# Part 3's routed steps right behind part 2's, dense steps last, and one turn of the weights by expert

## The chip, the cores and the metric

One core of a Trainium2 chip. The time is that of the device, in microseconds, of one execution; the median of three runs is shown, and one further execution was taken with the hardware profiler. Engines: TensorE (PE: matmuls and transposes, with PEld its weight loads), VectorE (DVE), ScalarE (ACT), GpSimd (POOL), SyncE (SP). SP, ACT and POOL each issue DMAs into a queue of their own: in the profile q1 is SP's, q10 ScalarE's, q0 GpSimd's. Sixteen DMA engines serve them.

## What is computed

A layer of three blocks on x (4 batches, 1024 tokens, 64 channels), all in float32; cut to what matters here:

```python
h = prelu((dg * (q @ k.T)) @ v @ Wo + bo)                # token mixing, dg: 1024 x 1024
h = h + ssm(layernorm(h))                                # a gated scan over 128 states
def ffn(x):                                              # x = layernorm(h); 16 experts, hidden 128
    probs = softmax(x @ gate_w + gate_b)
    top_probs, top_idx = top_k(probs, 2)                 # the two best experts of each token
    dispatch = one_hot(top_idx) * normalised(top_probs)  # 0 but for two experts
    hidden = silu(x @ w1[e]) * (x @ w2[e])               # for each expert e
    return sum over e of dispatch[e] * (hidden @ w3[e])
h = h + ffn(layernorm(h))
```

## The kernel before, in words

The tokens are cut into four *units* of 1024 rows (two batches by 512 tokens). Token mixing and the scan run unit by unit in *beats*: in every beat each engine takes, in its own order, the work that falls due. The table `BEAT` says at which beat behind the end of a unit's mixing a step is issued (first number; the second one is for the last unit, which has nothing behind it to run beside). A beat is only a place in an engine's own sequence: an engine that has nothing to wait for runs ahead.

The expert block is done in two ways. Units 0, 1 and 2 (*parts* 1, 2 and 3) are **routed**: GpSimd scatters the rows to slots in DRAM sorted by expert (`scatter`, 16 indirect DMAs a part), SP loads slots again (`load_slots`, 256 KB for a pair of steps), PE turns them into `acc` (`turn_slots`), and each *step* is a group of four blocks of 128 rows, each block with the weights of one expert: two hidden products (`hidden`), silu on ScalarE, the gated product on DVE (`gated`), and the result (`result`) into the one bank `turn`. ScalarE copies the results of a pair to one of `RES_BUFS = 2` buffers and stores them to DRAM on its own queue (`take_result`); GpSimd gathers them back (`gather`), and DVE adds them with their weights (`combine`). A group's first 16 blocks belong to experts in order, the others take their weights from DRAM (`load_weights`, by the number of the owner that DVE worked out).

The last unit is **dense**: all 16 experts on all rows, in 2 halves, so 32 steps (`hidden_dense`, `result_dense`). The weight of an expert for a row comes in through the second operand: `weighed[e] = x * dispatch[e]`. For that the weights by expert are turned (`turn_given`, PE; `take_given`, ScalarE copies them to `given_t`), stored (`store_given`, 2 DMAs of 32 KB), and loaded again, broadcast over 64 partitions, into the memory of `dg` (`spread_given`, 8 DMAs of 512 KB: `dg<-given` in the profile); DVE multiplies them by the turned rows `nT2` (`weigh`). Each half's sum is kept in PSUM, copied (`take_sum`), turned (`turn_sum`) and added (`add_sum`).

All 56 steps stand in one list, `ITEMS`, two steps to a *position*; `DENSE_RUNS` says how many dense steps stand ahead of part 1, 2, 3 and behind them. Before: parts 1 and 2 (positions 0 to 7, routed pairs 0 to 7), five dense pairs (8 to 12), part 3 (13 to 16, routed pairs 8 to 11), eleven dense pairs (17 to 27). A position has four *pieces*, the same numbers on every engine: PE does the hidden products in 0 and 1, the results of the position before in 2, the turn of the slots two routed pairs ahead in 3; `FFN_RATES` says how many pieces fall into each beat from beat 65 on, the others follow behind the last beat. DVE multiplies the weights of position i+1 in pieces 0 and 1 of position i, before that position's gated products. `COMBINE_AFTER` and `ADD_AT` are positions too.

What sets the order around the change: `load_slots(i)` waits until `turn_slots(i - SLOT_BUFS)` is done; SP issues in order load 0, 1, ... with `load_weights` between them as `WEIGHTS_AFTER` says, and behind load `GIVEN_AFTER` the given stores, behind load `SPREAD_AFTER` the spread. `take_result(i)` waits for the store of pair i-2, and PE's next `result` into the bank waits for `take_result`:

```python
def take_result(i):
    s.wait_ge(res_done, ROUTED_POS[2 * i + 1] + 1)
    if i >= RES_BUFS:
        s.wait_ge(stored[i % RES_BUFS], 16 * (i // RES_BUFS))
    s.activation(res[:, i % RES_BUFS]..., result_bank, ACT.Copy).then_inc(res_read, 1)
```

Turning x, and turning the weights in two halves, stood in piece 0 of positions 3, 5 and 6 (`X_PAIR`, `GIVEN_PAIRS`). A pair below is a routed pair unless it is called dense, and a store is named by its pair.

Of the kernel before, what the change touches and what calls it, by code (L numbers as in the profile page):

```python
# [9 lines left out]
ACT = mybir.ActivationFunctionType  # L10
# [4 lines left out]
P = 128  # L15
# [31 lines left out]
def part_and_group(n):  # L47
# [21 lines left out]


BEAT = {
    "relu": (0, 1), "sq1": (2, 2), "std1": (2, 4), "tanh_table": (4, 4), "turned": (5, 5), "tanh": (14, 7),
    "keep": (15, 12), "half": (21, 22), "sqrt_table": (14, 15), "sq2": (18, 18), "std2": (18, 18), "h": (20, 21),
    "center1": (3, 2), "turn": (6, 6), "d": (7, 6), "x": (8, 10), "b": (10, 12), "c": (13, 15), "out": (15, 16),
    "center2": (17, 17), "turn_h": (21, 17), "count": (24, 20), "owner_row": (27, 13), "prelu": (0, 1),
    "var1": (0, 2), "scale1": (5, 3), "xs": (9, 10), "bx": (10, 13), "scan0": (11, 15), "scan1": (12, 15),
    "read": (13, 15), "residual": (14, 16), "var2": (17, 18), "scale2": (18, 18), "logits": (19, 18),
    "mark0": (20, 19), "one0": (22, 19), "mark1": (22, 19), "one1": (23, 19), "place": (25, 27), "slots": (25, 28),
    "spread": (25, 28), "owners": (29, 34), "weights": (24, 24), "dispatch": (4, 26),
}  # L80

ROUTING = ("count", "owner_row", "place", "slots", "spread", "owners")
DENSE_WORK = ("dispatch",)
MIX_LAG = 1
MIX_BUFS = 3
PV_LAG = 3
# [1 line left out]
BEATS = UNITS * UB - 2 + PV_LAG + max(last for _, last in BEAT.values()) + 1  # L88
PROJ1_BEATS = {5: "V", 7: "K0", 8: "Q0", 9: "K1", 10: "Q1"}
GATE_W_BEAT = 12  # L90
SLOT_BUFS = 2
ACT_BUFS = 4

WEIGHTS_AFTER = (-2, -2, -2, -1, 0, 3, 3, 6, 7, 7, 9, 11)

GIVEN_AFTER = 9
SPREAD_AFTER = 9

X_PAIR = 3
GIVEN_PAIRS = (5, 6)  # L100
FFN_BEAT = 65

FFN_RATES = (1, 2, 1, 2, 1, 1, 0, 1, 0, 1, 1, 1, 2, 0, 1, 1, 1, 1, 2, 3, 0, 3, 0, 1)
POOL_ORDER = ("s0", "s1", "s2", "g0", "g1", "g2")
PIECES = 4
WEIGHT_BUFS = 8
# [4 lines left out]


LEAD = 2
DENSE_RUNS = (0, 0, 10, 22)

FIRST_TURN = 19


def items():
# [9 lines left out]
ITEMS = items()  # L129
ROUTED_POS = [ITEMS.index(("routed", g)) for g in range(ROUTED)]  # L130
DENSE_POS = [ITEMS.index(("dense", k)) for k in range(DENSE)]
COMBINE_AFTER = (13, 17, 20, 22, 24, 27)
WARM = 50
WARM2 = 20

# [27 lines left out]
def expert_pieces_at(m):  # L163
    k = m - FFN_BEAT
    if not 0 <= k < len(FFN_RATES):
        return []
    first = sum(FFN_RATES[:k])
    return [piece_at(i) for i in range(first, first + FFN_RATES[k])]

# [30 lines left out]
def build_layer(nc, xT, dgT, wqk, vecs, wssm, wgate, rows, wvo, wy, w12, w3, out):  # L200
    with ExitStack() as ctx:
        def sb(name, shape, dt=F32):
            return ctx.enter_context(nc.sbuf_tensor(name, shape, dt))
# [83 lines left out]
        res = sb("res", [P, RES_BUFS, 2 * GB, D])  # L287
        back_v = sb("back_v", [P, PARTS, UT, 2, D])

        nT2 = sb("nT2", [P, CW])  # L290
        dispatch = sb("dispatch", [P, 2, UT, NE])
        given_t = mixed[0:NE, 0]
        sum_t = sb("sum_t", [P, 2, CW // 2])

        weighed = dg[:, :, :, :].rearrange("p a j t -> p (a j) t")

# [75 lines left out]
        x_bank = side[:, 0, :]  # L372

        def given_bank(b):
            return side[0:NE, 1 - b, :]

        def turned_sum(c):
            return side[:, 1, 0:GB * D]
# [33 lines left out]
        def _(sp):  # L412
# [35 lines left out]

            def store_given():

                sp.wait_ge(given_done, BH)
                for b in range(BH):
                    sp.dma_start(given_dram[b], given_t[:, b, :]).then_inc(given_stored, 16)

# [127 lines left out]
        def _(s):  # L582
# [42 lines left out]
            def load_table(u, n, func):  # L625
                s.activation(spare[:, 4 * u + n:4 * u + n + 1], eps[:, :], func)
# [21 lines left out]
            def take_x(u):  # L648
                s.wait_ge(x_turned, 1)
                s.activation(nT2[:, :], x_bank, ACT.Copy).then_inc(nT2_done, 1)  # L650

            def take_given(b):
                s.wait_ge(given_turned, b + 1)
                s.activation(given_t[:, b, :], given_bank(b), ACT.Copy).then_inc(given_done, 1)

            def take_sum(c):
                s.wait_ge(res_done, DENSE_POS[(c + 1) * NE - 1] + 1)
# [28 lines left out]
            def expert_piece(i, piece):  # L686
                if piece == 0 and routed_pair(i + 1) is not None:
                    take_slots(routed_pair(i + 1))
                if piece in (1, 2) and 0 <= i < ALL_PAIRS:
                    silus(2 * i + piece - 1)  # L690
                if piece == 1 and i == X_PAIR:
                    take_x(DENSE_UNIT)
                if piece == 1 and i in GIVEN_PAIRS:
                    take_given(GIVEN_PAIRS.index(i))
                if piece == 3:
                    if routed_pair(i - 1) is not None:
                        take_result(routed_pair(i - 1))
                    if i in END_AT:
                        take_sum(END_AT.index(i))
# [9 lines left out]
            for m in range(BEATS):  # L709
                if m in PROJ1_BEATS and PROJ1_BEATS[m] != "V":  # L710
                    take_kq(1, PROJ1_BEATS[m])
                for u in due("h", m):
                    take_h(u)
                for u in due("sq2", m):
                    take_raw(u)
                    norm_squares(1, u)
                for u in due("std2", m):
                    norm_std(1, u)
                for u in due("relu", m):
                    relus(u)  # L720
                    if u == 0:
                        load_table(u, 1, ACT.Sqrt)
                for u in due("sq1", m):
                    norm_squares(0, u)
                for u in due("std1", m):
                    norm_std(0, u)
                for u in due("tanh_table", m):
                    load_table(u, 2, ACT.Tanh)
                for u in due("turned", m):
                    take_turned(u)  # L730
                for u in due("tanh", m):
                    take_d(u)
                for u in due("half", m):
                    half_tanhs(u)
                for u in due("keep", m):
                    take_keep(u)
                for u in due("sqrt_table", m):
                    load_table(u, 3, ACT.Sqrt)
                for n, piece in expert_pieces_at(m):
                    expert_piece(n, piece)  # L740

# [4 lines left out]
        def _(pe):  # L746
# [112 lines left out]
            def ssm_out(u):  # L859
                pe.wait_ge(read_done, u + 1)  # L860
                for b in range(BH):
                    mm = pe.matmul(side[rows_b(b), 0, :], wy_sb[:, :], read[:, b, :], start=True, stop=True)
                mm.then_inc(wy_done, 1)
# [115 lines left out]
                                   w, start=True, stop=True)  # L979
                mm.then_inc(res_done, 1)  # L980

            def turn_given(b):
                pe.wait_ge(dispatch_done, 1)
                if b == 0:
                    pe.wait_ge(h_done, UNITS)
                else:
                    pe.wait_ge(nT2_done, 1)
                for t in range(TT):
                    mm = pe.transpose(given_bank(b)[:, t * P:(t + 1) * P], dispatch[:, 0, t * BH + b, :], ident[:, :])
                mm.then_inc(given_turned, 1)  # L990

            def hidden_dense(p):
# [14 lines left out]
            def result_dense(p):  # L1007
                c, e = divmod(ITEMS[p][1], NE)
                if c == 0 and e == 0:
                    pe.wait_ge(given_done, BH)  # L1010
                if c == 1 and e == 0:
                    pe.wait_ge(sum_done, 1)
                pe.wait_ge(act_done, p + 1)
                for b in range(BH):
                    mm = pe.matmul(sum_bank[rows_b(b), :], w3_sb[:, e * D:(e + 1) * D], act[:, p % ACT_BUFS, b, :],  # L1015
                                   start=e == 0, stop=e == NE - 1)
                mm.then_inc(res_done, 1)
# [9 lines left out]
            def expert_piece(i, piece):  # L1027
                if piece in (0, 1) and 0 <= i < ALL_PAIRS:
                    p = 2 * i + piece
                    if ITEMS[p][0] == "routed":  # L1030
                        for q in range(PAIRS):
                            hidden(p, q)
                    else:
                        hidden_dense(p)
                if piece == 0 and i == X_PAIR:
                    turn_x(DENSE_UNIT)
                if piece == 0 and i in GIVEN_PAIRS:
                    turn_given(GIVEN_PAIRS.index(i))
                if piece == 2 and 1 <= i <= ALL_PAIRS:
                    for p in (2 * i - 2, 2 * i - 1):  # L1040
                        (result if ITEMS[p][0] == "routed" else result_dense)(p)
                if piece == 3:
                    if routed_pair(i + 2) is not None:
                        turn_slots(routed_pair(i + 2))
                    if i in TURN_AT:
                        turn_sum(TURN_AT.index(i))
# [16 lines left out]
            for m in range(BEATS):  # L1063
# [33 lines left out]
                    product_c(u)  # L1097
                for u in due("out", m):
                    ssm_out(u)
                for n, piece in expert_pieces_at(m):  # L1100
                    expert_piece(n, piece)

# [316 lines left out]
```

## Time and profile before

| | |
|---|---|
| median of three runs | 260.6 us (256.89, 260.6, 261.01) |
| the profiled execution | 255.62 us, of which 253.9 are its span (first to last instruction) |
| PE busy | 229.4 us (90%) |
| DVE / ACT / POOL busy | 161.2 us (63%) / 113.8 us (45%) / 99.2 us (39%) |
| moved by DMA | 29.74 MB |

The profile is of one execution. Busy time is summed over the span; the views of a stretch (windows, timeline) tell where an engine stood, the chain of waits which work ended last at each moment and what released it. A line number is one of the kernel printed above. Times within the span are counted from its first instruction.

### The profile page before, as it was taken

The page shows a single profiled execution, that of the slowest core. Times are in us where ns is not written, and L with a number is a line of the kernel's source. Part 1 is how long each engine was busy: PE and PEld are TensorE (multiplying, and loading weights), DVE is VectorE, ACT ScalarE, POOL GpSimd, SP SyncE. Part 2 cuts the span into 40 slices and gives each one's busy share as a digit, 9 for nine tenths or more (in the row PEclk, how much of TensorE's full clock was granted, in tenths as well). Part 3 has the DMA queues.
Part 4 walks back from the last instruction along what each step waited for, and adds up shares of the span by engine and source line. Part 5 has one row for each costly group of instructions (what it writes and reads, how often), then busy time and mean ns, then how long its engine had stood idle before and what let it go on. Part 6 is the DMA issues. An engine that isn't in the chain of part 4 may idle for free.

```text
span 253.9 us, 4651 instructions
## 1 busy us (share of the span) xinstructions
PE 229.4 (90%) x1645; PEld 137.6 (54%) x1645; DVE 161.2 (63%) x286; ACT 113.8 (45%) x259; POOL 99.2 (39%) x119
## 2 busy tenths in 40 slices
PE   8999999999988999787598899993599999999994
PEld 8635233324422253223467589883476699766661
DVE  0265155598699959996679566420667627867663
ACT  2221307712764067703968586452034454443341
POOL 6000000000004775087736772177800677267720
PEclk9999999999999999999979999999599999999999
DMA  5999993000000132103432427669998543512301
GB/s 152 340 364 388 295 199 86 0 0 1 4 0 10 35 119 87 41 21 103 116 95 65 110 51 174 151 157 236 219 237 195 123 98 80 123 33 49 70 16 41
DMA packets 45990, 29.74 MB, mean 117 GB/s; under 512 B 32688, under 2 KB 41072, under 8 KB 45456
## 3 DMA queue, kind: packets, MB, share of 16 engines
q1 hardware_dynamic: 30416, 23.15, 34.6%
q10 hardware_dynamic: 12480, 3.15, 5.8%
q0 software_dynamic: 3072, 3.15, 5.0%
q8 instruction: 13, 0.21, 0.3%
q14 instruction: 9, 0.07, 0.1%
HBM read 20.46 MB, written 8.98 MB: 116 GB/s over the span
## 4 chain that ended last, share of the span: by engine, by line
PE 62%; DVE 20%; ACT 6%; issue 6%; DMA 4%; SPq 0%; ACTq 0%; POOL 0%; DVEq 0%; POOLq 0%
PE ring L1003 13%; PE ring L961 8%; PE turn L978 8%; PE side L1015 6%; PE ring L792 6%; DVE mixed L1131 6%; PE acc L806 5%; PE side L833 4%; ACT squares L611 3%; DMA dg<-given 3%; PE ring L749 3%; PE side L765 2%; DVE drive L1164 2%; DVE drive L1158 2%; DVE state L1173 1%
## 5 line engine op out<-in xcount | busy, mean ns | idle before, releaser
L559 POOL DMA_INDIRECT slots<-n,slot_i x48 | 48.2, 1003 | 100.2 <-DVE slot_i L1238 86.5
L569 POOL DMA_INDIRECT back_v<-results,slot_i x48 | 47.2, 983 | 41.7 <-DMA results<-res 28.0
L1265 DVE TENSOR_TENSOR act<-ring,silu 128x512 f32<-128x512 f32 x56 | 38.2, 689 | 31.1 <-ACT silu L674 30.3
L674 ACT ACTIVATE silu<-ring 128x512 f32<-128x512 f32 x56 | 33.3, 597 | 38.7 <-PE ring L1003 31.2
L1131 DVE TENSOR_TENSOR mixed<-ring,dg 128x1024 f32<-128x1024 f32 x32 | 38.5, 1215 | 6.8 <-PE ring L792 6.8
L806 PE MATMUL acc<-mixed,v 128*64 128x512 f32 x128 | 33.9, 615 | 0.2
L792 PE MATMUL ring<-kq 64*128 64x512 f32 x128 | 33.6, 622 | 0.1
L1003 PE MATMUL ring<-nT,w_sb 64*128 64x256 f32 x128 | 21.8, 419 | 6.9 <-DVE act L1265 6.9
L978 PE MATMUL turn<-w_sb,act 128*128 128x64 f32 (+1 forms) x192 | 24.0, 278 | 0.0
L978 PEld LDWEIGHTS turn<-w_sb,act 128*128 128x128 f32 x192 | 22.4, 192 | 2.2 <-issue 1.0
L833 PE MATMUL side<-nT,wssm_sb 64*128 64x512 f32 x64 | 18.5, 656 | 5.5 <-DVE drive L1158 2.9
L792 PEld LDWEIGHTS ring<-kq 64*128 64x128 f32 x128 | 10.6, 185 | 17.7 <-issue 15.1
L1003 PE MATMUL ring<-dg,w_sb 64*128 64x256 f32 x128 | 20.1, 392 | 0.0
L595 ACT ACTIVATE hT<-acc,vec 128x512 f32<-128x512 f32 x4 | 2.7, 687 | 36.0 <-PE acc L806 36.0
L1003 PEld LDWEIGHTS ring<-nT,w_sb 64*128 64x128 f32 x128 | 11.6, 194 | 12.1 <-DVE dg L1278 7.0
L1015 PE MATMUL side<-act,w_sb 128*64 128x256 f32 x128 | 17.3, 392 | 0.0
L806 PEld LDWEIGHTS acc<-mixed,v 128*64 128x64 f32 x128 | 6.6, 135 | 18.4 <-issue 9.1
L1278 DVE TENSOR_TENSOR dg<-dg,nT 128x512 f32<-128x512 f32 x16 | 10.3, 683 | 9.3 <-DMA dg<-given 9.3
L1003 PEld LDWEIGHTS ring<-dg,w_sb 64*128 64x128 f32 x128 | 13.1, 196 | 1.6
L961 PEld LDWEIGHTS ring<-slots_t,w_sb 64*128 64x128 f32 x192 | 12.2, 197 | 2.4 <-issue 2.1
L961 PE MATMUL ring<-slots_t,w_shared 64*128 64x128 f32 x192 | 13.1, 281 | 0.4 <-DVE act L1265 0.4
L961 PE MATMUL ring<-slots_t,w_sb 64*128 64x128 f32 x192 | 13.2, 286 | 0.0
(147 smaller groups left out, 293.7 us busy)
## 6 DMA issues: line engine op xcount, KB each, us to landing
dg<-dgT SPq DMA_DIRECT2D x8, 512.0 KB, 8.8
dg<-given SPq DMA_DIRECT2D x8, 512.0 KB, 12.2
slots<-zeros SPq DMA_DIRECT2D x3, 1024.0 KB, 13.3
w_shared<-w SPq DMA_DIRECT2D x48, 64.0 KB, 2.4
slots<-slots SPq DMA_DIRECT2D x12, 256.0 KB
results<-res ACTq DMA_DIRECT2D x12, 256.0 KB
w_sb<-w SPq DMA_DIRECT2D x2, 1024.0 KB, 14.3
xs<-xT SPq DMA_DIRECT2D x4, 256.0 KB, 7.1
```

The source lines that it names most:

```text
L559: pool.indirect_dma_start(out=slots_dram[r], out_offset=bass.IndirectOffsetOnAxis(ap=slot_i[:, r, k, i:i + 1], axis=0), in_=n2[:, u % 2, i ...
L569: pool.indirect_dma_start(out=back_v[:, r, i, k, :], out_offset=None, in_=results_dram[r], in_offset=bass.IndirectOffsetOnAxis(ap=slot_i[: ...
L674: s.activation(silu[:, n % 2], hidden_banks(n)[:, :, 0:PAIRS * P], ACT.Silu).then_inc(silu_done, 1)
L792: mm = pe.matmul(ring[:, 2 * (step % 2) + b, :], kq[rows_b(b), hh, 0, j * P:(j + 1) * P], kq[rows_b(b), hh, 1, th * CW:(th + 1) * CW], sta ...
L806: mm = pe.matmul(acc[rows_b(b), :], v[:, u // 2, j, b, :], mixed[:, step % MIX_BUFS, b, :], start=j == 0, stop=j == JT - 1)
L833: mm = pe.matmul(side[:, b, :], wssm_sb[rows_b(b), col:col + CH], nT[rows_b(b), :], start=True, stop=True)
L961: mm = pe.matmul(hidden_banks(p)[:, b, c:c + P], w[:, part * HID:(part + 1) * HID], slots_t[rows_b(b), n // 2 % 2, n % 2 * PAIRS + q, :], ...
L978: mm = pe.matmul(result_bank[:, (n % 2 * GB + k) * D:(n % 2 * GB + k + 1) * D], act[:, p % ACT_BUFS, k % 2, k // 2 * P:(k // 2 + 1) * P], ...
L1003: mm = pe.matmul(hidden_banks(p)[:, b, part * PAIRS * P:(part + 1) * PAIRS * P], w12_sb[rows_b(b), e, part * HID:(part + 1) * HID], x, sta ...
L1015: mm = pe.matmul(sum_bank[rows_b(b), :], w3_sb[:, e * D:(e + 1) * D], act[:, p % ACT_BUFS, b, :], start=e == 0, stop=e == NE - 1)
L1131: dve.tensor_tensor(mixed[:, step % MIX_BUFS], ring[:, r:r + 2, :], dg[:, u % 2, j, :].unsqueeze(1).broadcast_to([P, BH, CW]), ALU.mult).t ...
L1265: dve.tensor_tensor(act[:, n % ACT_BUFS], hidden_banks(n)[:, :, PAIRS * P:2 * PAIRS * P], silu[:, n % 2], ALU.mult).then_inc(act_done, 1)
```

## The change

The list becomes parts 1, 2 and 3 (positions 0 to 11), then all 16 dense pairs (12 to 27): `DENSE_RUNS`. There are four slot buffers for two; their room comes from `nT2`, now laid over `squares`, and `sum_t`, now over `n1`. The dense unit's x is turned and its weights by expert are turned at beats of their own (`x_turn`, `x_taken`, `given_turn`, `given_taken`): the weights in one piece, eight transposes into both banks of `side`, then one copy. The given stores and the spread stand behind slot load 11, the last, in place of load 9. With two slot buffers load 9 waited for the turn of pair 7, and with four load 11 waits for the same. `BEAT`, `FFN_RATES`, `WEIGHTS_AFTER`, `COMBINE_AFTER` and `FIRST_TURN` have other numbers. In the engines' sequences these give: PE takes the turn and the first product of a unit's norm (`turn`, `d`) one score step earlier; DVE takes `bx` and the first scan behind the next mix, and `owners` behind the last mix; the last unit's steps shift by some places among the pieces of positions -1 to 4; `take_h` of the last unit comes later.

```diff
 BEAT = {
...
-    "center1": (3, 2), "turn": (6, 6), "d": (7, 6), "x": (8, 10), "b": (10, 12), "c": (13, 15), "out": (15, 16),
-    "center2": (17, 17), "turn_h": (21, 17), "count": (24, 20), "owner_row": (27, 13), "prelu": (0, 1),
-    "var1": (0, 2), "scale1": (5, 3), "xs": (9, 10), "bx": (10, 13), "scan0": (11, 15), "scan1": (12, 15),
...
-    "spread": (25, 28), "owners": (29, 34), "weights": (24, 24), "dispatch": (4, 26),
+    "center1": (3, 4), "turn": (5, 6), "d": (6, 7), "x": (8, 8), "b": (10, 12), "c": (13, 15), "out": (15, 16),
+    "center2": (17, 17), "turn_h": (21, 18), "count": (24, 21), "owner_row": (28, 14), "prelu": (0, 0),
+    "var1": (0, 2), "scale1": (4, 3), "xs": (9, 9), "bx": (12, 13), "scan0": (13, 14), "scan1": (13, 14),
...
+    "spread": (25, 29), "owners": (30, 41), "weights": (24, 23), "dispatch": (1, 29), "x_turn": (5, 22),
+    "x_taken": (1, 23), "given_turn": (3, 23), "given_taken": (7, 24),
 }
-SLOT_BUFS = 2
+SLOT_BUFS = 4
-WEIGHTS_AFTER = (-2, -2, -2, -1, 0, 3, 3, 6, 7, 7, 9, 11)
-GIVEN_AFTER = 9
-SPREAD_AFTER = 9
-X_PAIR = 3
-GIVEN_PAIRS = (5, 6)
+WEIGHTS_AFTER = (-2, -2, -2, -1, 0, 2, 3, 4, 5, 6, 9, 9)
+GIVEN_AFTER = 11
+SPREAD_AFTER = 11
-FFN_RATES = (1, 2, 1, 2, 1, 1, 0, 1, 0, 1, 1, 1, 2, 0, 1, 1, 1, 1, 2, 3, 0, 3, 0, 1)
+FFN_RATES = (1, 2, 1, 2, 1, 1, 0, 1, 0, 1, 1, 1, 1, 0, 1, 3, 1, 1, 2, 2, 1, 2, 1, 1)
-DENSE_RUNS = (0, 0, 10, 22)
-FIRST_TURN = 19
+DENSE_RUNS = (0, 0, 0, 32)
+FIRST_TURN = 22
-COMBINE_AFTER = (13, 17, 20, 22, 24, 27)
+COMBINE_AFTER = (12, 16, 19, 23, 25, 26)
...
-        nT2 = sb("nT2", [P, CW])
+        nT2 = squares[:, :, :].rearrange("p i d -> p (i d)")
-        sum_t = sb("sum_t", [P, 2, CW // 2])
+        sum_t = n1[:, :, :].rearrange("p (c i) d -> p c (i d)", c=2)
...
-            def take_given(b):
-                s.wait_ge(given_turned, b + 1)
-                s.activation(given_t[:, b, :], given_bank(b), ACT.Copy).then_inc(given_done, 1)
+            def take_given(u):
+                s.wait_ge(given_turned, 1)
+                s.activation(given_t[:, :, :], side[0:NE, :, :], ACT.Copy).then_inc(given_done, 1)
...
-            def turn_given(b):
+            def turn_given(u):
+
                 pe.wait_ge(dispatch_done, 1)
-                if b == 0:
-                    pe.wait_ge(h_done, UNITS)
-                else:
-                    pe.wait_ge(nT2_done, 1)
-                for t in range(TT):
-                    mm = pe.transpose(given_bank(b)[:, t * P:(t + 1) * P], dispatch[:, 0, t * BH + b, :], ident[:, :])
+                pe.wait_ge(nT2_done, 1)
+                pe.wait_ge(h_done, u + 1)
+                for b in range(BH):
+                    for t in range(TT):
+                        mm = pe.transpose(given_bank(b)[:, t * P:(t + 1) * P], dispatch[:, 0, t * BH + b, :], ident[:, :])
                 mm.then_inc(given_turned, 1)
```

## Rows read from the trace of the kernel before

**Rows 1.** The page's 40 slices: granted TensorE clock in tenths.

```profile
PEclk9999999999999999999979999999599999999999
```

**Rows 2.** Windows: stretch, its length, busy by engine, clock, DMA share, GB/s.

```profile
174.00:181.00 7.00, 0.27 (x2) 0.30 (x4) 2.31 (x4) 0.51 (x1) 5.48 (x6) 0.77 1.01 216
181.00:184.50 3.50, 3.50 (x17) 2.49 (x16) 2.07 (x4) 0.60 (x1) 2.84 (x3) 0.50 1.01 223
```

**Rows 3.** Chain of waits: start, us, engine, tile; a routed pair, a given turn.

```profile
155.87 1.99 PE ring L961 x32
157.85 1.93 PE turn L978 x16
159.78 0.44 PE acc L924 x4
...
161.31 0.54 PE side L989 x4
```

**Rows 4.** Chain of waits: the hole, dense pairs, the last results.

```profile
171.71 6.96 DMA dg<-given
...
180.73 3.78 PE ring L1003 x16
...
186.49 1.93 PE ring L1003 x16
188.42 1.01 PE side L1015 x8
...
247.83 2.10 PE side L1015 x16
```

**Rows 5.** Timeline, 153 to 175 us: start, us, engine, line, operation, out<-in.

```profile
153.16 0.95 POOL L559 DMA_INDIRECT slots<-n,slot_i  x1 [0.30 <-issue]
...
164.70 0.61 PE L924 MATMUL acc<-ident,slots 128*128 128x128 f32 x4
...
167.59 0.80 SPq L453 DMA_DIRECT2D given<-mixed  x2
...
170.62 0.37 ACTq L683 DMA_DIRECT2D results<-res  x1
...
171.20 5.37 SPq L461 DMA_DIRECT2D dg<-given  x8
...
171.87 2.00 PE L978 MATMUL turn<-w_sb,act 128*128 x16
...
174.54 0.40 ACTq L683 DMA_DIRECT2D results<-res  x1
```

**Rows 6.** DMA queues, 171.4 to 172.6 us: packets, MB, share of 16 engines.

```profile
q10 hardware_dynamic: 854, 0.22, 84.3%
```

**Rows 7.** DMA queues, 173.4 to 181 us.

```profile
q1 hardware_dynamic: 245, 1.61, 95.1%
```

**Rows 8.** DMA queues, 181 to 192.8 us.

```profile
q1 hardware_dynamic: 360, 2.36, 85.9%
...
q10 hardware_dynamic: 362, 0.09, 5.9%
```

**Rows 9.** DMA queues, 193.2 to 197 us.

```profile
q10 hardware_dynamic: 1661, 0.42, 50.4%
```

**Rows 10.** Timeline: the last store of part 2, the first call of gather 1.

```profile
187.16 0.37 ACTq L683 DMA_DIRECT2D results<-res  x1
...
197.50 0.94 POOL L569 DMA_INDIRECT back_v<-results,slot_i  x1 [13.05 <-DMA results<-res]
```

**Rows 11.** Waits of PE: who for whom, us in total, times, longest.

```profile
PE side L833 <- ACT tnh L637: 1.8, 3, 0.8
```

**Rows 12.** Timeline of DVE: a combine and the gated products behind it.

```profile
225.21 0.68 DVE L1305 TENSOR_TENSOR back_v<-back_v,weight 128x512 f32<-128x512 f32 x1
...
226.73 1.51 DVE L1265 TENSOR_TENSOR act<-ring,silu 128x512 f32<-128x512 f32 x2
```

**Rows 13.** The page's groups: the weighs; count, busy, mean ns, idle before.

```profile
L1278 DVE TENSOR_TENSOR dg<-dg,nT 128x512 f32<-128x512 f32 x16 | 10.3, 683 | 9.3 <-DMA dg<-given 9.3
```

More of the change, by code:

```diff
@@ L71 @@
 BEAT = {
-    "relu": (0, 1), "sq1": (2, 2), "std1": (2, 4), "tanh_table": (4, 4), "turned": (5, 5), "tanh": (14, 7),
-    "keep": (15, 12), "half": (21, 22), "sqrt_table": (14, 15), "sq2": (18, 18), "std2": (18, 18), "h": (20, 21),
-    "center1": (3, 2), "turn": (6, 6), "d": (7, 6), "x": (8, 10), "b": (10, 12), "c": (13, 15), "out": (15, 16),
-    "center2": (17, 17), "turn_h": (21, 17), "count": (24, 20), "owner_row": (27, 13), "prelu": (0, 1),
-    "var1": (0, 2), "scale1": (5, 3), "xs": (9, 10), "bx": (10, 13), "scan0": (11, 15), "scan1": (12, 15),
-    "read": (13, 15), "residual": (14, 16), "var2": (17, 18), "scale2": (18, 18), "logits": (19, 18),
-    "mark0": (20, 19), "one0": (22, 19), "mark1": (22, 19), "one1": (23, 19), "place": (25, 27), "slots": (25, 28),
-    "spread": (25, 28), "owners": (29, 34), "weights": (24, 24), "dispatch": (4, 26),
+    "relu": (0, 0), "sq1": (1, 3), "std1": (1, 4), "tanh_table": (2, 5), "turned": (5, 5), "tanh": (10, 6),
+    "keep": (15, 13), "half": (21, 22), "sqrt_table": (15, 14), "sq2": (17, 18), "std2": (17, 18), "h": (21, 23),
+    "center1": (3, 4), "turn": (5, 6), "d": (6, 7), "x": (8, 8), "b": (10, 12), "c": (13, 15), "out": (15, 16),
+    "center2": (17, 17), "turn_h": (21, 18), "count": (24, 21), "owner_row": (28, 14), "prelu": (0, 0),
+    "var1": (0, 2), "scale1": (4, 3), "xs": (9, 9), "bx": (12, 13), "scan0": (13, 14), "scan1": (13, 14),
+    "read": (13, 16), "residual": (14, 16), "var2": (17, 18), "scale2": (18, 19), "logits": (19, 19),
+    "mark0": (20, 19), "one0": (23, 20), "mark1": (23, 21), "one1": (23, 21), "place": (25, 24), "slots": (25, 28),
+    "spread": (25, 29), "owners": (30, 41), "weights": (24, 23), "dispatch": (1, 29), "x_turn": (5, 22),
+    "x_taken": (1, 23), "given_turn": (3, 23), "given_taken": (7, 24),
 }
 ROUTING = ("count", "owner_row", "place", "slots", "spread", "owners")
-DENSE_WORK = ("dispatch",)
+DENSE_WORK = ("dispatch", "x_turn", "x_taken", "given_turn", "given_taken")
 MIX_LAG = 1
@@ L374, in given_bank @@
         def given_bank(b):
-            return side[0:NE, 1 - b, :]
+            return side[0:NE, b, :]
         def turned_sum(c):
@@ L449, in store_given @@
             def store_given():
-                sp.wait_ge(given_done, BH)
+                sp.wait_ge(given_done, 1)
                 for b in range(BH):
@@ L690, in expert_piece @@
                     silus(2 * i + piece - 1)
[L691 to L694, printed above, removed]
                 if piece == 3:
@@ L738, in _ @@
                     load_table(u, 3, ACT.Sqrt)
+                for u in due("x_taken", m):
+                    take_x(u)
+                for u in due("given_taken", m):
+                    take_given(u)
                 for n, piece in expert_pieces_at(m):
@@ L1034, in expert_piece @@
                         hidden_dense(p)
[L1035 to L1038, printed above, removed]
                 if piece == 2 and 1 <= i <= ALL_PAIRS:
@@ L1099, in _ @@
                     ssm_out(u)
+                for u in due("x_turn", m):
+                    turn_x(u)
+                for u in due("given_turn", m):
+                    turn_given(u)
                 for n, piece in expert_pieces_at(m):
```

2 lines of the change are left out of this document (1 added, 1 removed).

## The prediction

> **What bounds the kernel now.** I read the page's slices first: PE is busy nine tenths of the span (the table above), at the upper clock nearly throughout, and the one deep fall of PEclk is at two thirds of the span [rows 1]. The windows put it at 174 to 184.5 us: PE does 0.27 us of work in seven, then 3.5 us at a granted clock of 0.50, the lower level (1.2 GHz; elsewhere 2.4) [rows 2]. The chain of waits says what the hole waits for: the first spread load `dg<-given`, 6.96 us from its issue, which the first dense step needs [rows 4]; it is issued when the turned weights are stored [rows 5]. The last PE work before the hole ends at 173.87 [rows 5] and the first dense product starts at 180.73: 6.86 us idle. That product takes 3.78 us against 1.93 for the same 16 matmuls later: 1.85 lost to the lower clock [rows 4]. So the hole costs 8.7 us. On both sides of it PE sets the pace: a routed pair is 1.99 + 1.93 + 0.44 = 4.36 us [rows 3], a dense pair 1.93 + 1.01 = 2.94 [rows 4]. A new order leaves PE's work as it is, so 8.7 is about all that it can gain.
>
> **The change, part by part.** *Order of the pairs.* Routed pairs 8 to 11 (part 3) follow pair 7 at once, and the first dense product comes four routed pairs, some 17.4 us, later. Part 3's slots can be there: its last scatter is issued at 153.16 [rows 5], and their first turn, at position 6, comes at about 170. The spread is issued at the same place as before (behind a slot load that waits for the turn of pair 7), so the first dense step finds its rows landed and the hole goes: -8.7.
>
> *What the spread now runs beside.* This is the term that decides. Eight spread DMAs of 512 KB are issued from 171.20 on [rows 5]. Their packets fill q1 until about 193: 245 packets of 6.6 KB in 173.4 to 181, 95% of the DMA engines' time. In that stretch there is no line for q10 at all, though a result store (ScalarE's queue, q10) was issued at 174.54 [rows 5, 7]. From 181 to 192.8 q10 gets one small packet for each spread packet, 362 against 360 [rows 8]; a store has 1024 rows of 256 B. So the store of 174.54 and the next, of 187.16, drain only behind the spread: 1661 packets in 193.2 to 197 [rows 9], and gather 1 starts at 197.50, 13 us late [rows 10]. The first of the two took some 20 us. Before, nobody needed it: dense pairs follow, which store nothing. After, pairs 8 to 11 produce results all through the spread, and there are still two `res` buffers. `take_result(i)` on ScalarE waits for store i-2; behind it in ScalarE's queue stand the next silus, and PE's next `result` waits for it too, for it writes the same PSUM bank.
>
> Which store is caught: let T be the end of the turn of pair 7, 165.3 before. After, SP issues the last slot load at T, the two given stores 0.5 later (the weights are turned at about 160, well ahead), and the spread 3.6 us behind the first of these, as before (167.59 to 171.20) [rows 5]: at T+4.1, or T+5 if they queue behind that slot load. In 171.4 to 172.6 q1 has no line yet [rows 6]: its packets come 1.45 us or so behind the issue, so at T+5.6 to T+6.5. Store 5 is issued 0.67 behind pair 5's results (as 174.54 is behind 173.87), at T + 1.99 + 1.93 + 0.7 = T+4.6; before, most of its packets, 854, ran 0.8 to 2 us behind its issue at 170.62 [rows 5, 6]; so here from T+5.5 to T+7.2. Before, it was nearly through when the spread's packets came; after, the two start together, and I take it that store 5 is caught.
>
> Price. T itself: 165.3, plus 0.54 for the second given turn, which is now ahead of it [rows 3], plus 0.5 from the main loop (below): 166.3. The spread runs from 172.3 for 20.6 us as before, to 192.9; store 5 lands at about 193.7, and its buffer is refilled at 194.3. PE, unhindered, ends the hidden products of pair 9 at T + 3 x 4.36 + 1.99 and 0.5 of small gaps, 181.9, and then stands at pair 8's results: 12.4 us. Behind so long a pause the clock is at the lower level again, as before: 1.85. Together +14.3. If store 5 slips through, store 6 is caught, and PE stands one pair later, from 186.2 to 194.5, with 0.3 behind it on silus: 8.6 + 1.85 = +10.5. Later stores add nothing: once the spread is out, two drain in under 4 us [rows 9]. The lower bound is no wait: that needs a store within about 8 us, for take_result(8) comes two pairs (8.7 us) behind take_result(6); undisturbed, it is about 3 [rows 5, 6].
>
> The Trainium skill ("DMA: Bandwidth & Descriptors", section "Queues, rings and completion order") says that each DMA engine serves its queues in turn, a whole packet of some 9 to 17 descriptors at a time; a store of 64 rows per engine would then need four to seven turns. The trace shows one row per turn, and for seven microseconds none; by the rule the change would end as the rival "fair turns" below.
>
> *Four slot buffers.* They let the last slot loads leave before the spread, so part 3 is not held at its input. Nothing else: 0, hidden behind the routed products; the names laid over `squares` and `n1` add no instruction.
>
> *Weights turned in one piece.* The same eight transposes, and one copy of 16x1024 for two of 16x512. PE stands at `turn_given` for DVE's dispatch, which comes behind the tenth gated product; behind PE wait the turn of pair 6 and pair 5. From the tenth hidden product on, PE has a turn and a routed result of its own first, about 2.4 us [rows 3]; a silu, a gated product (0.75 [rows 12]) and the small dispatch steps come to about as much. Wait: 0 to 0.6, I take 0.
>
> *Beats of the main loop.* PE takes `turn` and `d` ahead of a score step and stands for `scale1` there, but later in the unit it waits for the tanh anyway (1.8 us in three units) [rows 11]. On DVE `bx` moves behind a mix and `owners` ahead of `residual`, with DVE nearly full. I get 0.2 us a unit, three units: +0.5; bounds -1 (half of that wait gone) and +1.5 (0.5 a unit).
>
> *Combines.* They fall at positions 12, 16, 19, 23, 25 and 26. At 16 a combine (1.5, from 225.21 to 226.73) meets two weighs of 0.68 and two gated products: 4.4 us of DVE in a dense pair of 2.94. A combine alone was just hidden [rows 12, 13]. I take +0.9, bounds 0 and 1.4. Gathers 1 and 2 take some 20 us each (16 calls of 0.94 and their gaps [rows 10]), so the last ends near 237, and position 26 comes at about 249. The end (sum, turn, add, store: 4 us from 249.93 [rows 4]) stays.
>
> **Sum** from the span of 253.9: -8.7 + 0.5 + 0.9 = 246.6 without the store wait. With store 5 caught: 246.6 + 14.3 = 260.9; with store 6: 257.1. The profiled execution took 255.62 for its span, 1.7 more: 262.6 and 258.8. The three runs shown are 1.3, 5.0 and 5.4 above it; I add 2.9, the mean of all four executions less the profiled one: 265.5.
>
> **Rivals.**
> *Caught at store 5* (my forecast): 7.0 us, 2.7% slower than the profiled execution. For it: the missing packets [rows 7] and the common start at about T+5.6. Against: half a microsecond decides.
> *Caught at store 6*: 3.2 us, 1.2% slower, no change that can be told. It decides if the spread's packets come some 1.5 us later against store 5 than I reckon, if the given stores land late, say.
> *Fair turns*, the case on the faster side: the stores land in about 3 us even beside the spread, PE never waits: 246.6 + 1.7 = 248.3, 2.9% faster. The point is a landing of 8 us. The last store before landed in 10.2 (187.16 to about 197.4 [rows 10]); with that for all of them take_result(8) and (10) come 2 us late each, the pairs 3.5 in all: 251.8, 1.5% faster. For it: that store, and the equal counts [rows 8]. Against: the store of 174.54, which needed twice as long.
> *The change does not do what it says*: the first dense step still waits for its rows. They would have to land 10 us later behind their issue than they did; almost no chance.
>
> **How the numbers follow.** About 2% (5.1 us) can be told from no change. Store 5: 0.50; store 6: 0.30; fair turns: 0.15; anything else: 0.05. The terms are good to some 2.5 us, so three quarters of the first case are over 2% slower (0.38), a fifth of the second (0.06): slower 0.45. Most of fair turns is faster: 0.13. The rest is same: 0.42. The likeliest case alone gives 260 to 270, from the profiled execution's scale to the median's (5.0 higher) with the errors. The range of 8 in 10 takes in store 6 and the slow end of fair turns: 252 to 270.
>
> **What would show it.** Right: no idle ahead of the first dense product; PE idle of 8 to 12 us between 181 and 195, ended by ScalarE's copy of a result; no q10 packets for some seven microseconds behind the spread's start; a second stretch at clock 0.50 behind the pause. Wrong: routed pairs at 4.4 us each all through the spread and the first dense product near 192; then the stores got through, and the time is near 248 to 252. Step by step: T near 166.3 (else the main loop moved), the spread's issue at T+4 to T+5, DVE some 0.9 late at position 16.

## The result: 1.5% slower, by a pause at the stores of part 3

The changed kernel takes 261.82 us in the median of ten runs (260.66 to 265.08), the kernel before 259.04 in ten runs beside it (256.61 to 261.01). The ratio of 1.0145, with a 95% interval of [1.0091, 1.0198], is that of the means of the runs in the faster state, 261.77 and 258.04, with one run after and three before left out as slow. So the change is slower, clear of the noise, but by less than the 2% that the prediction takes as what can be told from no change. The profiled executions stand further apart: 262.02 us for a span of 260.3 after, 255.62 for 253.9 before, which is below all ten runs of the kernel before.

The hole at the first dense step is gone, as forecast, and a larger one stands ten microseconds later. Two lines of the page after, the 40 slices of PE's busy share and of the granted clock, and the group of the copies of results on ScalarE (count, busy, mean ns, then its idle time and what ended most of it):

```profile
PE   8999998999898998787799999999208999899994
...
PEclk9999999999999999999689999999855899999998
...
L678 ACT ACTIVATE res<-turn 128x512 f32<-128x512 f32 x12 | 7.1, 595 | 26.9 <-DMA results<-res 15.3
```

Before, PEclk had one 5, at slice 29 [rows 1]; now PE is nearly idle in slices 29 and 30, and the clock stands at 5 in 30 and 31. The chain of waits after (start, us, engine, tile) names the cause:

```profile
173.55 21.96 DMA results<-res
...
196.24 3.68 PE turn L976 x16
199.92 3.72 PE ring L959 x32
203.64 2.25 PE turn L976 x16
205.89 1.93 PE ring L1001 x16
```

The store of pair 6 takes 21.96 us from issue to landing. ScalarE's copy of pair 8's results needs its buffer, and PE, with pair 9's results next, needs the PSUM bank that this copy empties. The first dense product follows at once at 205.89, at full speed. PE's waits after (total, times, longest) give the prices:

```profile
PE turn L976 <- ACT res L678: 12.2, 1, 12.2
...
PE acc L922 <- DMA slots<-slots: 1.9, 1, 1.9
...
PE ring L1001 <- DVE act L1263: 0.9, 1, 0.9
...
PE side L987 <- DVE dispatch L1270: 0.6, 1, 0.6
```

The windows after (columns as in [rows 2]) show the running stretch beside the spread, the pause, and the slow clock behind it:

```profile
174.00:181.00 7.00, 7.00 (x89) 6.59 (x87) 2.72 (x4) 3.96 (x7) 5.17 (x7) 1.00 1.03 220
181.00:194.00 13.00, 3.03 (x42) 2.67 (x41) 0.04 (x1) 0.00 (x0) 1.79 (x2) 0.74 1.03 221
196.00:205.00 9.00, 8.76 (x58) 8.41 (x58) 3.87 (x7) 3.56 (x7) 6.14 (x7) 0.54 0.38 78
```

The first is where the old hole was [rows 2]: PE is now busy in all seven microseconds. In 196 to 205 it is at the lower level: 3.68 for 1.93, 3.72 for 1.99 and 2.25 for 1.93 make 3.8 us lost.

What came when, from the timeline after (SP's and ScalarE's issues, and the turn of pair 7 on PE):

```profile
160.04 5.81 SPq L483 DMA_DIRECT2D w_shared<-w  x8
164.01 0.61 PE L922 MATMUL acc<-ident,slots 128*128 128x128 f32 x4
165.90 1.31 SPq L468 DMA_DIRECT2D slots<-slots  x2
167.25 1.60 SPq L451 DMA_DIRECT2D given<-mixed  x2
169.20 0.37 ACTq L681 DMA_DIRECT2D results<-res  x1
171.51 5.39 SPq L459 DMA_DIRECT2D dg<-given  x8
173.55 0.39 ACTq L681 DMA_DIRECT2D results<-res  x1
177.91 0.37 ACTq L681 DMA_DIRECT2D results<-res  x1
```

The turn of pair 7 ends at 164.62 (T). The spread starts at 171.51, T+6.9, 2.3 us behind store 5 (169.20). Store 5 gets through; store 6 (173.55) meets the spread's packets. The DMA queues after, of 173.5 to 180 us (packets, MB, share of 16 engines), and then of 194 to 195:

```profile
q1 hardware_dynamic: 209, 1.43, 97.6%
...
q10 hardware_dynamic: 25, 0.01, 0.8%
...
q10 hardware_dynamic: 995, 0.25, 113.7%
```

In six and a half microseconds the stores' queue moves 25 of the 1024 rows of store 6; when the spread is out, 995 rows of stores 6 and 7 go in one microsecond.

### The profile page after: what moved, and what is told of

Same layout as the page of the kernel before. It is cut to its first block, busy times and chain, and to the rows that moved or that the text cites. A ratio compares the mean times of both kernels' runs of the same rounds, so it can differ in the third digit from the quotient of the medians.

```text
span 260.3 us, 4649 instructions
## 1 busy us (share of the span) xinstructions
PE 229.0 (88%) x1645; PEld 141.2 (54%) x1645; DVE 160.9 (62%) x286; ACT 113.2 (43%) x258; POOL 98.7 (38%) x119
## 3 DMA queue, kind: packets, MB, share of 16 engines
HBM read 20.46 MB, written 8.98 MB: 113 GB/s over the span
## 4 chain that ended last, share of the span: by engine, by line
PE 53%; DVE 22%; issue 10%; DMA 8%; ACT 6%; POOL 0%; DVEq 0%; ACTq 0%; POOLq 0%
PE ring L1001 11%; DMA results<-res 8%; PE turn L976 6%; PE ring L790 6%; PE ring L959 6%; PE side L1013 5%; PE acc L804 5%; DVE mixed L1129 5%; PE ring L747 3%; ACT squares L609 2%; PE side L763 2%; DVE state L1171 2%; PE side L831 2%; DVE drive L1162 2%; DVE act L1263 2%
## 5 line engine op out<-in xcount | busy, mean ns | idle before, releaser
L557 POOL DMA_INDIRECT slots<-n,slot_i x48 | 47.2, 982 | 101.9 <-DVE slot_i L1236 88.2
L976 PE MATMUL turn<-w_sb,act 128*128 128x64 f32 (+1 forms) x192 | 25.9, 292 | 12.2 <-ACT res L678 12.2
L804 PE MATMUL acc<-mixed,v 128*64 128x512 f32 x128 | 32.8, 611 | 0.2
L976 PEld LDWEIGHTS turn<-w_sb,act 128*128 128x128 f32 x192 | 24.3, 206 | 14.4 <-ACT res L678 12.4
L1001 PE MATMUL ring<-squares,w_sb 64*128 64x256 f32 x128 | 20.9, 402 | 0.9 <-DVE act L1263 0.9
L1001 PE MATMUL ring<-dg,w_sb 64*128 64x256 f32 x128 | 19.2, 376 | 0.0
L678 ACT ACTIVATE res<-turn 128x512 f32<-128x512 f32 x12 | 7.1, 595 | 26.9 <-DMA results<-res 15.3
L1001 PEld LDWEIGHTS ring<-squares,w_sb 64*128 64x128 f32 x128 | 11.1, 186 | 6.9 <-issue 3.4
L959 PE MATMUL ring<-slots_t,w_shared 64*128 64x128 f32 x192 | 14.3, 305 | 0.0
L959 PEld LDWEIGHTS ring<-slots_t,w_shared 64*128 64x128 f32 x192 | 12.9, 211 | 1.8 <-issue 1.7
```

Source lines behind the costliest of these rows:

```text
L557: pool.indirect_dma_start(out=slots_dram[r], out_offset=bass.IndirectOffsetOnAxis(ap=slot_i[:, r, k, i:i + 1], axis=0), in_=n2[:, u % 2, i ...
L804: mm = pe.matmul(acc[rows_b(b), :], v[:, u // 2, j, b, :], mixed[:, step % MIX_BUFS, b, :], start=j == 0, stop=j == JT - 1)
L959: mm = pe.matmul(hidden_banks(p)[:, b, c:c + P], w[:, part * HID:(part + 1) * HID], slots_t[rows_b(b), n // 2 % 2, n % 2 * PAIRS + q, :], ...
L976: mm = pe.matmul(result_bank[:, (n % 2 * GB + k) * D:(n % 2 * GB + k + 1) * D], act[:, p % ACT_BUFS, k % 2, k // 2 * P:(k // 2 + 1) * P], ...
L1001: mm = pe.matmul(hidden_banks(p)[:, b, part * PAIRS * P:(part + 1) * PAIRS * P], w12_sb[rows_b(b), e, part * HID:(part + 1) * HID], x, sta ...
```

## The experiments

Two theories stood at the start. *S*: a store's 256-byte rows are held behind the spread's 8 KB rows, and with two buffers PE pays. *D*: the DMA engines are simply full (their share is 1.03 in the windows), so any order that brings the same bytes costs the same. A third, *Q*, was that the pause belongs to the new order and would stand without the spread too. Where no ratio is given, the time is of one execution; beside these runs the kernel before took 255.5 to 262.0 us, so what such a run shows is read from its chain and its waits more than from its total.

**A quarter of the spread.** Only the first two of the spread's eight DMAs are issued, so three quarters of the dense steps work with rows that were not refreshed.

```diff
-                    for i in range(GIVEN_LOADS):
-                        spread_given(i)
+                    spread_given(0)
...
-                dve.wait_ge(ld_given[e // (NE // GIVEN_LOADS)], 16 * BH)
+                dve.wait_ge(ld_given[0], 16 * BH)
```

> The changed kernel, but of the four quarters of the spread only the first (two DMAs of 512 KB) is issued; the others are left out, so the dense steps of experts 4 to 15 multiply what lies in that memory. Theory S (the result stores of ScalarE's queue stand behind the spread's rows, and with two buffers the copy of pair 8's results waits for store 6): the spread's rows are out some 5 us behind their start at 173, store 6 of 173.55 lands by about 179, before it is needed at 181.6. The 12.2 us pause at pair 8's results goes, and with it the slow clock behind it (3.7 + 3.7 + 2.25 us of PE work for 5.9): 260.3 - 12.2 - 3.8 = 244.3 us of span. Rival Q (the pause comes from two buffers being too few at this pace, or from slots or weights, whatever the spread does): a pause of several us stays at the same place, span above 250.

Measured: 245.54 us, span 243.8. PE waits nowhere for a result; in the chain of this kernel routed pairs follow each other through the whole stretch:

```profile
185.56 1.99 PE ring L958 x32
187.54 1.93 PE turn L975 x16
189.47 1.93 PE ring L1000 x16
```

So the spread makes the pause, *Q* falls, and pause and slow clock together are worth 16.5 us of span (260.3 less 243.8).

**Rows of 1 KB in the spread.** The same bytes in sixteen DMAs instead of eight, each row an eighth as long; `weigh` then waits for twice as many landings, which the lines below do not show.

```diff
...
                 for b in range(BH):
-                    sp.dma_start(weighed[rows_b(b), e, :],
-                                 given_dram[b, e, :].unsqueeze(0).broadcast_to([D, NE // GIVEN_LOADS, CW])).then_inc(ld_given[i], 16)
+                    for c in range(2):
+                        t = slice(c * CW // 2, (c + 1) * CW // 2)
+                        sp.dma_start(weighed[rows_b(b), e, t],
+                                     given_dram[b, e, t].unsqueeze(0).broadcast_to([D, NE // GIVEN_LOADS, CW // 2])).then_inc(ld_given[i], 16)
...
```

> The changed kernel with the same 4 MB spread in rows of 1 KB instead of 8 KB: each of the eight DMAs is split in two by columns, 16 DMAs of 256 KB. Theory S (one row of a store per row of the spread, in turn): a spread row now holds a DMA engine about an eighth as long, so the 64 rows that a store has on each engine need some 4 to 6 us beside it; the store of pair 6 lands within 8 us, PE does not pause at pair 8's results, span about 245 to 247, 5 to 6% under the changed kernel and some 3% under the kernel before. Sixteen issues take SP about 10 us instead of 5.4; the first dense step at about 192 still finds its rows. Rival D (the DMA engines are simply full: a store waits for bandwidth, and the spread's size counts, not its rows): the store lands only when the 4 MB are through, the pause stays near 12 us and the span near 260.

Measured: 251.86 us, ratio 0.9749 [0.9634, 0.9863] against the kernel before in the same call; span 250.6, some 4 us more than expected. From the chain of this kernel (its lines stand two further down), and its waits of PE:

```profile
177.94 12.52 DMA results<-res
...
191.28 3.67 PE turn L978 x16
194.95 3.18 PE ring L1003 x16
```

```profile
PE turn L978 <- ACT res L680: 3.3, 1, 3.3
```

Store 6 is through by 179.5, while the spread still runs; store 7 is caught, for 12.52 us, and PE stands 3.3 instead of 12.2. The pause shrinks at equal bytes, which speaks against *D*. That the row length does it is not shown: the sixteen issues also take SP 13.79 us (about 10 expected) where the eight took 5.39, so less of the spread stands in the queue ahead of store 6, and this run does not tell the two apart. Nor do the stores get their turns evenly: q10 moves 776 packets in 175 to 178 us, none in 180 to 182, 635 in 184 to 186. Why it comes in bursts stays open.

**Four result buffers,** laid over a tile that is free by then.

```diff
-RES_BUFS = 2
+RES_BUFS = 4
...
-        res = sb("res", [P, RES_BUFS, 2 * GB, D])
+        res = xs[:, :, :].rearrange("p h (k n d) -> p (h k) n d", n=2 * GB, d=D)
```

> The changed kernel with four result buffers instead of two (they lie over xs, which is free by then). Theory S: store 6 still lands only at about 195.5, some 22 us behind its issue, but it is pair 10's copy that needs it, at about 190 with no pause ahead of it: PE stands once, 2 to 3 us, at pair 11's results (from about 193.6 to 196.2), with little or no slow clock: span 246 to 248. Rival Q (something else than the buffers holds PE here): the pause at pair 8's results stays, span near 260.

Measured: 255.39 us, span 253.7: a miss by 6 to 8 us. No copy waits for a buffer any more, yet PE stands, for something new. Timeline of ScalarE, then the waits of PE, in this kernel:

```profile
181.97 0.37 ACTq L681 DMA_DIRECT2D results<-xs  x1
...
186.74 8.98 ACTq L681 DMA_DIRECT2D results<-xs  x1
195.82 1.08 ACT L672 ACTIVATE silu<-ring 128x512 f32<-128x512 f32 x2 [9.11 <-issue]
```

```profile
PE ring L1001 <- DVE act L1263: 8.2, 2, 7.3
```

With three stores (173.26, 177.62, 181.97) still in the queue, the issue of the fourth takes 8.98 us on ScalarE where the others take 0.37 to 0.41; by its end 2,866 q10 packets have gone (173 to 195.7 us), where three stores make 3,120. The silus behind it are late, then DVE, then PE (7.3 us). More buffers move the wait from the buffer to the queue.

**The last weights earlier,** so that SP's list is free for the given stores sooner. This moves only the spread's start, by about 2 us against store 5.

```diff
-WEIGHTS_AFTER = (-2, -2, -2, -1, 0, 2, 3, 4, 5, 6, 9, 9)
+WEIGHTS_AFTER = (-2, -2, -2, -1, 0, 2, 3, 4, 5, 6, 7, 7)
```

> The changed kernel with the last two loads of weights (eight DMAs, 5.8 us of SP's queue at 160 to 165.9) put ahead of the slot load that waits for the last scatter, so that the given stores and the spread leave earlier: the spread at 169.0 to 169.7 (T + 4.1 to 5, T = 164.6) instead of 171.5. This is the order of times that my forecast reckoned with. Theory S, with store 5 issued at 169.2: its rows start with the spread's, it is caught, and PE stands one pair earlier, at pair 7 plus one (result of pair 8 waits for the copy of pair 7): from about 179.9 to 193.5, 13 to 14 us; a pair more is left behind it, so the span is about 261 to 262, one to two us over the changed kernel. If store 5 slips through: PE stands at the same place as now, but the spread ends 2 us earlier, span about 258.

Measured: 260.32 us, span 258.6. From the timeline of this kernel:

```profile
168.83 0.37 ACTq L681 DMA_DIRECT2D results<-res  x1
169.26 5.23 SPq L459 DMA_DIRECT2D dg<-given  x8
173.19 0.37 ACTq L681 DMA_DIRECT2D results<-res  x1
193.82 0.60 ACT L678 ACTIVATE res<-turn 128x512 f32<-128x512 f32 x1 [13.87 <-DMA results<-res]
```

The second of the two cases expected is what happened. Store 5 is issued only 0.43 us ahead of the spread and still gets through: 913 q10 packets in 169 to 171 us and 127 in 171 to 173, while the spread's first packets come in 171 to 173. So store 6 is the one caught, and PE stands 10.6. That is the race on which my forecast turned.

**The spread paced by the stores.** SP issues the second, third and fourth quarter of the spread only when the stores of pairs 6, 8 and 9 have landed. Bytes, rows and order of the pairs stay.

```diff
+SPREAD_PACE = (None, 6, 8, 9)
...
                 sp.wait_ge(given_stored, 16 * BH)
+                if SPREAD_PACE[i] is not None:
+                    sp.wait_ge(stored[SPREAD_PACE[i] % RES_BUFS], 16 * (SPREAD_PACE[i] // RES_BUFS + 1))
```

> The changed kernel, but SP issues the second, third and fourth quarter of the spread only when the stores of pairs 6, 8 and 9 have landed; the first goes out as now at 171.5. Theory S: each quarter (1 MB, 5.3 us) holds a store at most until its own end: store 6, issued at 173.5, lands by about 179.5 and not at 195.5, store 7 and 8 a few us behind their issue, all ahead of the copies that need them (181.6, 186, 190.3). No PE pause at a result, no second stretch at 1.2 GHz. The last quarter lands at about 200, position 15 needs it at about 202. Span 260.3 - 12.2 - 3.8 = 244.3, to 246 if the last quarter is late; 4 to 5% under the kernel before. Rival D (the store waits for bandwidth as such, or the pause has another source): 250 or more.

Measured: 246.16 us in the median of four runs (245.56 to 246.88), ratio 0.9593 [0.9545, 0.9641] against the kernel before, span 244.9. The chain, and PE's wait, in this kernel (lines three further down):

```profile
173.46 9.25 DMA results<-res
...
183.42 8.24 DMA results<-res
...
192.48 1.99 PE turn L979 x16
194.47 1.93 PE ring L1004 x16
```

```profile
PE turn L979 <- ACT res L681: 0.7, 1, 0.7
```

A store beside one quarter still needs 8 to 9 us, somewhat over the 6 that I expected, which two buffers and pairs of 4.36 us just bear: PE stands 0.7, and nothing behind it runs slow. The spread's issue now stretches over 21.82 us (from 172.59), and still ends ahead of the dense steps that need it. *D* falls as it was put: the same bytes cost PE 0.7 us instead of 12.2. They do take longer: the spread's last 8 KB rows go at about 203 us, where they went at about 194 in the changed kernel, and the stores use the gaps. This version beats both kernels.

**Results in rows of 2 KB.** Slots and results lie in DRAM by partition, so a store has 128 rows instead of 1024; it takes five small DVE steps more per part ahead of the scatter. The lines below show the store; the slot loads and the DVE steps change too.

```diff
...
-                s.dma_start(results_dram[r][g * GB * P:(g + 2) * GB * P, :]
-                            .rearrange("(n p) d -> p n d", p=P), res[:, i % RES_BUFS]).then_inc(stored[i % RES_BUFS], 16)
+                s.dma_start(results_dram[r].rearrange("(p n) d -> p n d", p=P)[:, g * GB:(g + 2) * GB, :],
+                            res[:, i % RES_BUFS]).then_inc(stored[i % RES_BUFS], 16)
...
```

> The changed kernel with its spread as it is, but the slots of a part lie in DRAM by partition (address = 32 times the row within a block, plus the block), so that a store and a slot load move 2 KB rows, 128 of them, in place of 1024 rows of 256 B. Four more small steps of DVE per part work out the address, about 0.2 us each, ahead of each scatter. Theory S (row for row against the spread's 8 KB rows, behind some 6 us without any): a store has 8 rows per DMA engine, about 4.5 us, so it lands some 11 us behind its issue and not 22: PE stands 1 us or so at pair 8's results and 1 to 3 us in all, span 246 to 249. Also, three stores in the queue no longer fill it. Rival D: the bytes are the same, so the pause is the same 12 us and the span about 261.

Measured: 254.17 us, span 252.4: 3.4 us above the span expected. From its chain:

```profile
176.66 13.01 DMA results<-res
...
192.76 3.34 PE ring L960 x32
```

An eighth of the rows lands in 13.01 us, where 11 were expected, and PE stands 3.3. Two parts can be told apart: q10 has no packet for the first 6.2 us behind the store's issue (176.66 to 182.8), as it had none for 4.5 in the changed kernel; then one goes for each of the spread's (135 of q10 beside 135 of q1 in 182.8 to 188). The added steps push the routing back as well: PE's waits for `drive` are 5.6 us where they were 3.0, and store 6 is issued 3.1 us later than in the changed kernel. So fewer rows shorten the second part of the landing here, not the first.

**The old order of the pairs,** with every other edit kept.

```diff
-DENSE_RUNS = (0, 0, 0, 32)
+DENSE_RUNS = (0, 0, 10, 22)
-FIRST_TURN = 22
+FIRST_TURN = 19
-COMBINE_AFTER = (12, 16, 19, 23, 25, 26)
+COMBINE_AFTER = (13, 17, 20, 22, 24, 27)
```

> The changed kernel with the order of the pairs put back (five dense pairs between part 2 and part 3, the combines and the turn of the first half's sum at their old positions); beats, four slot buffers, the weights turned in one piece and the place of the spread behind the last slot load stay. Theory S: stores of parts 1 and 2 are out before anybody needs their buffers, so no pause at a result; the hole at the first dense step is back and, with the spread issued 6.9 us behind the turn of pair 7 (5.9 before), about 1 us longer: 7 to 9 us idle and 1.9 us of slow clock; the rest of the change is worth the 1.2 us that the changed kernel is ahead at the turn of pair 7. Span 253 to 255. If the beats or the four buffers made the changed kernel slow, and not the order, the span is near 260.

Measured: 259.04 us, span 257.3, above both the kernel before and the 253 to 255 expected. No store is waited for; the hole at the first dense step is back, and larger. Its chain, from part 3's scatter to the first dense product, with SP's slot and weight loads between 157.6 and 166 left out:

```profile
153.07 4.53 DMA slots<-n,slot_i
...
166.03 2.69 SPq L451
...
168.78 3.21 DMA given<-mixed
172.00 0.47 SPq L459
...
172.52 9.33 DMA dg<-given
...
183.91 3.78 PE ring L1001 x16
```

The hole depends on when the spread leaves, and this chain says what that hangs on now: SP stands for part 3's scatter, then issues weights, slot loads and the given stores before the spread. PE stands 12.2 where it stood 6.86. Of the 5.4 us more, 0.8 is the spread's later issue (172.00 for 171.20), 2.4 the longer landing of its first load (9.33 for 6.96 [rows 4]), and 2.2 PE itself, which is done with its work ahead of the hole at 171.7 instead of 173.87. By these single executions the edits other than the order cost 3.4 us of span (257.3 less 253.9), and the order adds 3.0 to that (260.3); but seven runs of the kernel before, taken beside this one, have spans of 253.8 to 260.3, so this split is not firm.

This run also shows a store that starts with the spread and is not caught. The last store of part 2 is issued at 172.34, 0.34 us behind the spread's first issue. It moves no row before 176, while 52 of the spread's rows go (one of the eight DMAs has 64), and then all its rows in 176 to 178.5 (1,040 q10 packets, the number of a whole store, beside 68 of q1). So a store is not held merely because the spread has started. How much of the spread stands ahead of it in the queue may decide; no run here varies that alone.

## Why the prediction was right, and where it was not

The forecast was 265.5 us within 252 to 270, 260.9 for the span; it came out at 261.8 and 260.3. That the span agrees to 0.6 us is luck: it is the price of one case (*store 5*, held the likeliest) at the place of another. The *store 6* rival is what happened, and errors in other terms happened to make up the difference.

*The hole at the first dense step, -8.7*: right that it goes. No idle ahead of 205.89, no slow product there.

*Which store is caught*: wrong, and this is the step that failed. I had the spread leave at T+4.1 to T+5, and set store 5's packets against the spread's with half a microsecond between. The spread left at T+6.9. The waits of SP after show why: the first slot load of part 3 stood 8.8 us for its scatter, and the eight weight loads of the new WEIGHTS_AFTER, 5.81 us, stood behind it in SP's list, ahead of the given stores: these left at T+2.6 instead of T+0.5, and the spread 4.3 behind them instead of 3.6. I had looked at each in the diff and placed neither on SP's queue: "as before" was carried over to a list whose order had changed. The line (total, times, longest):

```profile
SPq L468 <- DMA slots<-n,slot_i: 11.0, 2, 8.8
```

Where those weights go earlier, the spread does leave at T+5.0 and store 5 at T+4.6, as I had them; but the spread's packets came some 1.7 us behind their issue, not 1.45, and store 5 was through. And the run with the old order shows a store issued 0.34 us behind the spread's first issue whose rows are all out 6.2 us behind its own issue, within the 8 us that the prediction gave a store. So the second half of the step, that a store which starts together with the spread is caught, did not hold either.

*The price of store 6*: the prediction gave 257.1 for it, the span was 260.3. It had PE stand from 186.2 to 194.5; it stood from 184.0 to 196.2. PE arrived 2.2 us sooner, 1.7 of it because T came sooner and the rest because the 0.5 of small gaps did not come, and left 1.7 later because the spread was issued later and its last rows went in 194 to 195, not at 192.9: 12.2 instead of 8.3.

*The slow clock behind it, +1.85*: mis-sized. It was 3.8 here; I had taken the loss behind a pause of 6.86 us [rows 2, 4] for a pause of nearly twice that length. The length alone does not settle it: with the old order a pause of 12.2 us cost 2.1 (3.78 and 2.19 for 1.93 each). What does stays open.

*The main loop, +0.5*: wrong in sign. T came at 164.62 where 165.84 would have been no change with the second given turn ahead of it: 1.2 us gained.

*Position 16, +0.9*: right to the tenth; it is PE's wait of 0.9 for `act` at L1001. *The weights turned in one piece, 0 to 0.6*: PE stood 0.59 for `dispatch`, the far end of the bound, not the 0 that I took; it lies ahead of T and is contained in it. *Four slot buffers, 0*: PE waited 1.9 us in all for a slot load at its turn, at 123 us, far ahead of this stretch.

The sum with measured terms: 253.9 - 1.2 - 8.7 + 12.2 + 3.8 + 0.9 = 260.9, against 260.3; 0.6 is left open. For the paced version it is 253.9 - 1.2 - 8.7 + 0.7 + 0.9 = 245.6 against 244.9.

*From the span to the median, +2.9*: wrong. The median of after lies on its profiled execution (261.8 and 262.0), that of before 3.4 above its own (259.0 and 255.6). So the sum above accounts for the 6.4 us between two single executions, not for the smaller difference between the medians. Ten runs of either spread over 4.4 us. The granted clock of a run goes with its time: of the fourteen runs of the kernel before that were taken beside the experiments, the two of 255.5 us had 0.977 and 0.978 (as the profiled one, 0.978), the nine of 256.1 to 258.2 had 0.964 to 0.966, and the three of 260.3 to 262.0 had 0.948 to 0.961. What moves the clock I have not found.

*Fair turns*: did not happen for stores 6 and 7; with rows of 1 KB store 6 got through in under 6 us, but store 7 did not. The Trainium skill ("DMA: Bandwidth & Descriptors", section "Queues, rings and completion order") lets the queues of an engine take turns by packets of several descriptors; the trace of the changed kernel, with 25 q10 rows beside 209 of q1 in its first 6.5 us and 59 beside 62 in 182 to 184, differs, and the measurement decides. What holds q10 back altogether in the first 4.5 of them, no run here settles.

## What to carry to other kernels

When work moves next to a large transfer, list every small store that will be in flight beside it and who needs its buffer; a store that cost nothing can become the bound. Pacing the large transfer by the small ones (a wait on the queue that has time) costs no bytes and no buffers, and was worth more here than more buffers or other row lengths. And to say which transfer leaves first, write out the issuing queue's whole list with what each entry waits for, since here a store 0.34 us behind the large transfer's first issue got through and one 2.04 us behind it was caught.

## What the hardware showed that I had not expected

- An issue can stand: the fourth store on ScalarE's queue, with three of 1024 rows unfinished, held ScalarE 8.98 us where one takes 0.37 to 0.41. With two result buffers, where no more than two stores are ever unfinished, no issue stood (0.37 to 0.41 in the changed kernel; 0.33 to 0.35 with 128 rows per store).
- The loss to the lower clock behind a pause of PE is not fixed: 1.85 us behind 6.86 [rows 4], 3.8 behind 12.2 (clock 0.54 from 196 to 205), but 2.1 behind the 12.2 of the old order, 3.0 behind the 3.3 of the kernel with 1 KB rows (3.67 for 1.93, 3.18 for 1.93) and 1.4 behind the same pause in the one with 2 KB results.
- A store of 128 rows of 2 KB, beside the spread, took 13.01 us; one of 1024 rows of 256 B took 21.96. Both include some microseconds without any row of the store (6.2 and 4.5), which the number of rows does not explain.
